# Other places in a hand-written order: step times of the attention stage and 50 moved turns

## The edit

Only the order changes. No instruction is added or removed: both orders have the same 5444 turns. All step tables get other values; a few lines stand here for all:

```diff
 PAIR_STEPS = dict(
-    invert_sums=(8.23, 6.95, 9.18, 8.45),
-    turn_probs=(5.23, 4.33, 2.66, 2.07),
-    values=(8.8, 7.92, 8.73, 8.35),
...
+    invert_sums=(6.57, 6.96, 9.0, 8.51),
+    turn_probs=(3.93, 3.01, 3.47, 2.28),
+    values=(7.55, 8.84, 8.32, 8.66),
...
-QUERIES_LOAD, OUTPUT_LOAD, FOLD_STORE = 6.54, 41.67, 5.15
+QUERIES_LOAD, OUTPUT_LOAD, FOLD_STORE = 3.9, 42.47, 4.28
```

And 50 turns, which the step tables don't reach or reach for all heads alike, are moved by some places in the finished list:

```diff
-ORDER = [turn for turn in whole_order() if turn != PAUSE]
+SHIFTS = {
+    ('fold_out', 0): 7, ('halves', 7): -2, ('fold_out', 4): -8, ('transpose_latents', 11): 4,
...
+    ('split_weights', 0, 1): 2, ('output_add', 15, 2): 8, ('output_add', 15, 5): 2,
+    ('output', 15, 7): 3, ('turn_tile', 2): 2, ('attention_over',): 3,
+    ('split_weights', 1, 0): 3, ('split_weights', 1, 1): -4, ('split_weights', 1, 2): 10,
+    ('moments', 0, range(4, 5)): -3, ('moments', 0, range(5, 6)): -3, ('residual', 4): -1,
...
+    ('down', 5, 13): -4, ('down_part', 15): 2, ('inverse', 2, range(15, 16)): -1,
+}
+
+
+def shifted(turns):
+    return [turns[k] for k in sorted(range(len(turns)), key=lambda k: k + SHIFTS.get(turns[k], 0))]
+
+
+ORDER = shifted([turn for turn in whole_order() if turn != PAUSE])
```

More of the change, by code:

```diff
@@ L44 @@
 TILE_STEPS = dict(
[L45 to L48, removed]
+    minimum=(0.2, -0.65, -0.54, -0.43, -0.89, 0.17, 0.39, -0.15),
+    exponential=(1.8, 0.94, 2.11, 1.54, 0.93, 1.31, 0.42, 1.74),
+    split_high=(3.32, 2.37, 2.26, 1.81, 1.16, 1.4, 1.57, 1.74),
+    split_low=(1.8, 2.01, 2.83, 2.1, 2.29, 1.58, 1.57, 0.74),
 )
 PAIR_STEPS = dict(
-    invert_sums=(8.23, 6.95, 9.18, 8.45),
-    turn_probs=(5.23, 4.33, 2.66, 2.07),
-    values=(8.8, 7.92, 8.73, 8.35),
-    outputs_norm=(9.66, 10.06, 9.24, 9.25),
+    invert_sums=(6.57, 6.96, 9.0, 8.51),
+    turn_probs=(3.93, 3.01, 3.47, 2.28),
+    values=(7.55, 8.84, 8.32, 8.66),
+    outputs_norm=(8.34, 9.63, 9.4, 8.31),
 )
 CHUNK_STEPS = dict(
-    outputs_add=(14.98, 13.21),
+    outputs_add=(17.23, 13.26),
 )
 ROW_STEPS = dict(
-    outputs_turn=(14.61, 14.2),
-    outputs_high=(14.56, 14.28),
-    outputs_low=(14.46, 15.23),
+    outputs_turn=(14.44, 14.03),
+    outputs_high=(14.77, 14.72),
+    outputs_low=(13.72, 14.63),
 )
 QUERY_STEPS = dict(
[L69 to L72, removed]
+    queries=(0.41, 3.67),
+    queries_raw=(0.17, 3.99),
+    queries_swap=(0.99, 4.79),
+    queries_turn=(4.43, 6.88),
 )
 OUTPUT_STEPS = dict(
-    output=(12.97, 15.02, 20.12, 22.27, 28.99, 31.31, 37.63, 38.22),
-    output_add=(13.13, 15.43, 21.15, 23.0, 28.63, 30.85, 37.39, 38.77),
+    output=(12.54, 15.27, 20.32, 23.55, 28.43, 31.29, 36.73, 39.63),
+    output_add=(12.8, 15.24, 21.4, 22.74, 28.63, 31.17, 38.24, 39.21),
 )
 FOLD_STEPS = dict(
-    fold_values=(1.56, 0.95),
-    fold_high=(0.94, 0.98),
-    fold_low=(1.46, 0.41),
-)
-QUERIES_LOAD, OUTPUT_LOAD, FOLD_STORE = 6.54, 41.67, 5.15
-VALUES_LOAD = (3.0, 1.74)
-OUTPUT_STORE = (17.4, 24.37, 25.94, 26.01, 36.32, 37.12, 39.08, 49.46, 1.5)
+    fold_values=(1.03, 0.88),
+    fold_high=(1.03, 1.23),
+    fold_low=(1.43, 0.19),
+)
+QUERIES_LOAD, OUTPUT_LOAD, FOLD_STORE = 3.9, 42.47, 4.28
+VALUES_LOAD = (4.38, 1.66)
+OUTPUT_STORE = (19.03, 23.94, 27.18, 28.69, 34.27, 37.19, 39.5, 47.47, 1.5)
 LAST_OUTPUT = dict(output=(0.0,), output_add=(1.26,))
@@ L723, in whole_order @@
     yield from end
-ORDER = [turn for turn in whole_order() if turn != PAUSE]
+SHIFTS = {
+    ('fold_out', 0): 7, ('halves', 7): -2, ('fold_out', 4): -8, ('transpose_latents', 11): 4,
+    ('halves', 12): -12, ('transpose_latents', 13): 5, ('latents_high', 14): 3,
+    ('split_low', 501): 9, ('split_low', 502): 1, ('output', 14, 2): -6,
+    ('output_add', 14, 5): 5, ('output', 14, 7): -5, ('split_weights', 0, 0): -2,
+    ('moments', 1, range(0, 1)): -5, ('moments', 1, range(1, 2)): -3, ('output_add', 15, 1): 11,
+    ('split_weights', 0, 1): 2, ('output_add', 15, 2): 8, ('output_add', 15, 5): 2,
+    ('output', 15, 7): 3, ('turn_tile', 2): 2, ('attention_over',): 3,
+    ('split_weights', 1, 0): 3, ('split_weights', 1, 1): -4, ('split_weights', 1, 2): 10,
+    ('moments', 0, range(4, 5)): -3, ('moments', 0, range(5, 6)): -3, ('residual', 4): -1,
+    ('residual', 5): -1, ('gate_up', 1, 0, 0): 4, ('down', 0, 2): -7, ('turn_tile', 6): 2,
+    ('turn_tile', 7): 2, ('down', 0, 3): -1, ('down', 1, 2): 5, ('down', 1, 3): 7,
+    ('gate_up', 0, 1, 1): -4, ('moments', 0, range(12, 13)): -2, ('gate_up', 0, 2, 1): -2,
+    ('down', 5, 2): 5, ('down', 5, 3): 5, ('gate_up', 4, 2, 0): 2, ('down', 5, 7): 2,
+    ('down', 5, 10): 5, ('down', 5, 11): 5, ('down_part', 14): 1, ('down', 5, 12): -2,
+    ('down', 5, 13): -4, ('down_part', 15): 2, ('inverse', 2, range(15, 16)): -1,
[3 more added lines that the diff above has]
+ORDER = shifted([turn for turn in whole_order() if turn != PAUSE])
 UNIT = {turn[1:]: n for n, turn in enumerate(t for t in ORDER if t[0] == "gate_up")}
```

## The program it belongs to

```python
x = x + layernorm(attention(layernorm(x)))
x = x + layernorm(feed_forward(layernorm(x)))
```

```python
kv = x @ wkv_a.T
scores = (einsum('bshd,bthd->bhst', q_nope, k_nope) + einsum('bshd,btd->bhst', q_pe, k_pe)) * scale
out = einsum('bhst,bthd->bshd', softmax(causal(scores)), v).reshape(b, s, NH * V_DIM) @ wo.T
```

## Where the time went without the edit

| what | value |
|---|---|
| median of three runs | 1637.36 us |
| the profiled execution | 1637.05 us |
| its span, first to last instruction | 1635.2 us |
| mean granted clock of TensorE | 0.985 of full speed |
| busy: PE, DVE, ACT, POOL | 94%, 68%, 68%, 58% |
| DMA | 268.85 MB, nearly all on one queue |
| prologue, attention, feed-forward | to about 93, to about 1225, to the end |

### Its profile

The page is one execution under the profiler, slowest core; times in us unless marked ns, Lnnn a source line. Parts: engine busy times, 40 slices in busy tenths (PEclk is TensorE's granted clock), DMA queues, the critical chain, the costliest instruction groups (busy, mean ns, idle before and its releaser), DMA issues.

```text
span 1635.2 us, 30457 instructions
## 1 busy us (share of the span) xinstructions
PE 1534.8 (94%) x10720; PEld 1282.8 (78%) x10720; DVE 1113.3 (68%) x2509; ACT 1107.0 (68%) x2203; POOL 953.3 (58%) x913
## 2 busy tenths in 40 slices
PE   6878899999999999998999999999986999999997
PEld 5756788778788787887888888888865778888775
DVE  6867778778787787886788788888864432323344
ACT  5677788788787787887888888878856543212134
POOL 2557777677676777777777777877722221111124
PEclk9899999999999999999999999999998999999999
DMA  8659999999999999999999999999987101101022
GB/s 281 233 149 210 185 211 187 205 182 203 211 185 207 179 206 199 193 198 202 182 192 192 181 199 179 197 195 173 199 214 259 59 27 38 40 1 41 1 78 103
DMA packets 661096, 268.85 MB, mean 164 GB/s; under 512 B 608432, under 2 KB 619184, under 8 KB 658768
## 3 DMA queue, kind: packets, MB, share of 16 engines
q1 hardware_dynamic: 660944, 266.90, 76.0%
HBM read 69.70 MB, written 29.36 MB: 61 GB/s over the span
## 4 chain that ended last, share of the span: by engine, by line
PE 73%; ACT 6%; DVE 6%; POOL 5%; DMA 5%; issue 3%; SPq 2%; POOLq 0%; ACTq 0%; DVEq 0%
PE s_ps L1052 20%; PE x_ps L163 16%; PE f_ps L163 13%; PE o_ps L1066 12%; PE fd_ps L163 6%; DMA weff_in<-weff 2%; PE x_ps L1075 2%; DMA qs<-q_raw 1%; POOL qf L1656 1%; POOL q_low L1663 1%; SPq L853 1%; POOL qs L1653 1%; ACT pk L1269 1%; PE x_ps L1083 1%; ACT s_ps L1261 1%
## 5 line engine op out<-in xcount | busy, mean ns | idle before, releaser
L1484 DVE CUSTOM_DVE_ANT_0 s_ps<-s_ps,far_sb 128x512 f32<-128x512 f32 (+7 forms) x512 | 390.8, 764 | 150.3 <-PE s_ps L1052 141.1
L1261 ACT ACTIVATE s_ps<-s_ps,nbias 128x512 f32<-128x512 f32 (+7 forms) x512 | 361.9, 715 | 86.5 <-DVE nbias L1484 86.3
L1497 DVE SCALAR_TENSOR_TENSOR pk<-s_ps,pk 128x512 f16<-128x512 f32 (+7 forms) x512 | 377.1, 753 | 31.7 <-ACT pk L1269 26.3
L1269 ACT ACTIVATE pk<-s_ps 128x512 f16<-128x512 f32 (+7 forms) x512 | 334.6, 654 | 15.1 <-DMA pt<-pk 8.9
L1066 PE MATMUL o_ps<-lat,pt 128*128 128x130 f16 x4608 | 307.4, 220 | 9.0 <-ACT o_norm L1278 8.9
L1066 PEld LDWEIGHTS o_ps<-lat,pt 128*128 128x128 f16 x4608 | 269.5, 97 | 54.2 <-issue 51.1
L1052 PE MATMUL s_ps<-k_high,q_high 128*128 128x512 f32 (+3 forms) x768 | 283.3, 369 | 11.6 <-POOL q_low L1663 7.2
L1653 POOL TENSOR_TENSOR qs<-qs,sin_q 64x512 f32<-64x512 f32 x128 | 164.4, 1284 | 189.8 <-DMA qs<-q_raw 183.5
L1052 PE MATMUL s_ps<-k_low,q_high 128*128 128x512 f32 (+3 forms) x768 | 257.6, 343 | 0.0
L1694 POOL TENSOR_TENSOR mid_low<-mid,mid_high 128x512 fp32r<-128x512 f32 (+1 forms) x44 | 56.8, 1290 | 302.1 <-ACT mid_high L1358 302.1
L1052 PE MATMUL s_ps<-k_high,q_low 128*128 128x512 f32 (+3 forms) x768 | 221.1, 342 | 0.0
(11 more groups left out here) (142 smaller groups left out, 2609.4 us busy)
## 6 DMA issues: line engine op xcount, KB each, us to landing
weff_in<-weff SPq DMA_DIRECT2D x64, 256.0 KB, 3.3
qs<-q_raw SPq DMA_DIRECT2D x256, 64.0 KB, 2.2
weff<-weff_sb SPq DMA_DIRECT2D x8, 1024.0 KB, 5.3
wo_sb<-wo SPq DMA_DIRECT2D x16, 512.0 KB, 4.6
m_fold<-m_in SPq DMA_DIRECT2D x8, 1024.0 KB, 6.7
m_in<-m_fold SPq DMA_DIRECT2D x8, 1024.0 KB, 7.1
xin<-x SPq DMA_DIRECT2D x16, 256.0 KB, 4.2
wqn_sb<-wqn SPq DMA_DIRECT2D x8, 512.0 KB, 6.9
```

Of the source, the lines that this page charges most:

```text
L1261: e.activation(M.scores_of(i), M.scores_of(i), ACT.Exp, bias=M.nbias[:, i % 4:i % 4 + 1], scale=-1.0).then_inc(S.exp)
L1269: e.activation(M.halves_of(i)[:, :, 0, :], M.tiles_of(i), ACT.Copy, scale=P_SCALE).then_inc(S.p_high)
L1484: e.tensor_tensor_reduce(out=s, in0=s, in1=M.far_sb[:, SEQ - width:SEQ], scale=1.0, scalar=3e38, op0=ALU.add, op1=ALU.min, accum_out=M.nbi ...
L1497: e.scalar_tensor_tensor(out=M.halves_of(i)[:, :, 1, :], in0=M.tiles_of(i), scalar=P_SCALE, in1=M.halves_of(i)[:, :, 0, :], op0=ALU.mult, ...
```

## A guess before measuring

PE was taken as the bound, with SP's DMA queue close behind. Gains of 14.5 + 3.8 + 1 - 0.5 + 1.4 = 20.2 us off 1637.05 gave 1617 us, range 1604 to 1634.

## Timing with the edit

Run time went down by 1.5%.

The change takes **1613.05 us** in the median of four runs (1610.10 to 1617.85), the kernel before 1638.76 us beside it (1634.02 to 1640.92). The ratio is 0.9854, with a 95% interval of 0.983 to 0.9877, so 20 to 28 us less. The forecast was 1617 us, the range 1604 to 1634. The profiled execution of the change took 1610.10 us (its span 1608.3), 2.95 us under the median.

The account below looks back on a forecast made before the run.

Parts of the forecast that it names:

- Attention, 14.5 us forecast: All heads: load of weff 10, `values` 5.5 and q_low 2 us gained, new waits 3 us lost.
- The load of weff, 10 us: All heads: issued some 3.9 us earlier, ahead of a swap and a transpose, it wins 10 of 12.0 us of waits.
- `values`, 5.5 us: First sequence: a `values` put ahead of `fold_values` fills PE's wait for ACT's copy of the queries, 5.5 us gained.
- q_low, 2 us gained: Second job's scores, now behind a `values`, wait less for q_low although the swap lands later; ends 7.2 gained, 8 lost.
- New waits on ACT and DVE, 3 us lost: Attention: norm and inverse at other places among the scores' steps; priced by o_norm's 6.3 us wait, 3 us lost.
- First blocks, 3.8 + 1 - 0.5: Feed-forward start: shorter wait for f_tmp gains 3.8 us, less low clock 1 us; waits at attention's end lose 0.5 us.
- The end, 1.4 us: Kernel's end: `down 5,12` ahead of tile 14's six matmuls starts the last chain earlier, 1.4 us gained.
- The sign named for it: Kernel's end: the last `down` of group 5 should be followed by the end within 13 us.
- The prologue and other moved turns: Prologue and later `down`: beside waits under 1 us each, covered by PE's work; taken at nothing, ends 2 us either way.
- SP's bound: Rival: SP's DMA queue becomes the bound, attention gains only 6 to 8 us, time about 1625 us; chance 0.18.
- The late swap: Rival: swap behind the load lands 1.7 us later, POOL becomes the bound, time about 1662 us; chance 0.09.
- Give and take: Rival: new places add as many ACT and DVE waits as they remove, time 1634 us; chance 0.13.

Follow-up runs that it names:

- e2: The kernel before with only the load of weff moved, to step 3.9 instead of 6.54, ahead of a queries_swap and a turn_probs; ratio 0.9988.
- f1: The kernel before with all the new tables of the change but none of its moved turns (SHIFTS empty); ratio 0.9904.
- h1: The change with the load of weff back in its old place (5.9), behind the second queries_swap and the turn_probs after it; ratio 0.9922.
- f2: The kernel before with only the first `values` of each head moved, to 7.55 instead of 8.8, DVE's inverse left in place; ratio 1.0201.
- f4: The change with the load of weff one place later (4.85 instead of 3.9), just behind the second queries_swap; ratio 0.9886.
- f3: The kernel before with the first `values` of each head at 7.55 and the load of weff at 3.9; ratio 1.0198.

## Review

### Why the prediction was right, and where not

**What bounds the kernel.** PE with its idle time: this held. PE ran 102 matmuls more in 615 us. SP close behind fits e2, where q_low, which comes from SP's queue, took over what weff gave back; no run tested SP's queue by itself.

**Attention, 14.5 us forecast.** 15.5 us in the trace, 15.7 (12.6 to 18.8) in f1. Its terms:

- *The load of weff, 10 us.* The wait went as forecast, but the worth of the term is open. Undone in the change it is 11.1 us by the timings, uncertain by 5, and 4.9 us by the trace (h1); on the old tables it is 2.0 us by the timings and 3 to 5 by the trace (e2). In both q_low takes back a large part. That was the failing cover that the forecast named, q_low as what is late next.
- *`values`, 5.5 us.* The wait of the earlier trace rows is gone, so the sign fits, but the term isn't one. f2 shows the edit at 33 us slower without ACT's norm at its new place. For `values`, q_low and new waits together the forecast had 4.5 us. The timings give 15.7 - 11.1 = 4.6, uncertain by 6. The traces give more: with the load in its old place the new tables already have an attention of 1103.9 us (h1), 9 us below the three old ones. So the sum was right, and how much of that was luck in its parts stays open.
- *q_low, 2 us gained.* Wrong: its waits rose from 7.2 to 9.4 us. A `values` does cover it, as the forecast said, while the load stays where it was: 0.3 us are left in h1, none in f2. It is the load ahead of the swap that brings it back: 9.4 us with the load there, 6.5 behind the swap (f4).
- *New waits on ACT and DVE, 3 us lost.* In the trace 2.7 us for pt and 2.7 us more for pk; the wait for o_norm, which it was priced by, stayed at 6.4.

The swap behind the load. The landings of all swaps were 2.2 us in the median; in the change 2.6. One pair behind a load, issued at 688.0 and 688.5 us:

```profile
DMA to landing us min/median/max: 2.5/2.6/2.6
```

The load ahead of it was issued at 687.4 and landed after 3.1 us, at 690.5; the pair landed at 690.5 and 691.1. In the kernel before, the pair at 701.4 us had no load ahead of it:

```profile
DMA to landing us min/median/max: 1.9/2.0/2.0
```

The Trainium skill, "DMA: Bandwidth & Descriptors", section "Queues, rings and completion order", says that a DMA engine's increment of the semaphore lands only after every earlier write of that engine. The prediction took from it that a swap never reports before the load ahead of it, and the trace agrees: in all 43 places of the attention where a pair of swaps is right behind a load, the second swap landed at least 0.3 us after the load. (Both swaps of a pair count on one semaphore, so only the second's landing is firm.) It took 2.8 us in the median, against 2.05 us right behind a transpose. So the price is 0.6 us in the pair shown and 0.8 in the median; it is small beside what the load brings. The 7.3 us that the prediction read as a sign of the rule belong to a swap behind the load of m_in, not of weff; it landed 0.1 us after that load.

**First blocks, 3.8 + 1 - 0.5.** 4.8 us in the trace. The wait for f_tmp went by 8.0 instead of 4, and the `down` put in front waits 3.1 us itself. The term of 1 us for the clock isn't to be seen: from the last `values` to the last ft_ps turn it reads 0.94 before and 0.93 after.

**The end, 1.4 us.** 1.0 us from the last ft_ps turn on, and the same in each of the five kernels with the moves of the end. PE's last matmul begins 9.8 us before the end of the span, 10.7 before the change. The sign named for it was missed narrowly: the last `down` ends 13.6 us before the end, not within 13.

**The prologue and other moved turns, 0 with ends 2 us either way.** This is the step that failed. "PE's work covers them" was argued from waits under 1 us each, and the prologue has longer ones. Above all the term left out the clock: behind ten us with PE a quarter idle it was near half for the next ten. The profile's clock row averages 41 us in a slice and shows 8 there; a window of 10 us shows 0.57. The moves are worth 1 to 4 us. That they act through this stretch is likely, but f3 shows that the old order doesn't always have it.

**The rivals.** SP's bound: in e2 the waits move as it says, in the change the time doesn't. The late swap: there, at 0.6 to 0.8 us of landing and 0.5 us of issue and not 1.7 in all, and mostly covered. Give and take: this is what every larger part of the tables shows by itself, far worse than priced; as a whole they don't.

### What to carry to other kernels

When an order written by hand is changed as a whole, price the whole: a table of places that wins 16 us as a whole lost 33 to 330 us in five of its parts, since each place is right only beside its partners on the other engines. Before moving a step, list who must be done before it (here the norm of the pair before) and what stands behind the engine that waits for it (here the minimum behind the inverse), and move those too. For a long load in a shared queue no rule came out of these runs: ahead of the short swap it made q_low late, ahead of a transpose it made ACT late in one place and not in the other. Try each place, and look at who waits for what is right behind it. And where two kernels are 5 us apart, compare the same stretch of both traces before a timing that is uncertain by 5 us.

### What the runs showed of the hardware

- The granted clock near half for ten us (0.50 to 0.58, that is 1.2 GHz of 2.4 for most of it) came behind ten us with PE a quarter idle in nine of the ten kernels with the old prologue. In the tenth, f3, PE had no idle time in those ten us, the clock read 0.66 there, and 1.00 behind them. With the new prologue the later window was at 1.00 in all four.
- The first scores vary by several us between executions with the same or nearly the same order of turns ahead of them: 93.6 to 97.8 us in ten. A stretch of 5 us in one profile is no measurement of a move there; its own timing is needed.
- Two short DMAs of 64 KB behind one of 256 KB landed 2.5 and 2.6 us after their issue, a pair with no load ahead of it 1.9 and 2.0 us: 0.6 us between them. Over the attention the second of a pair took 2.8 us in the median right behind a load (43 pairs) and 2.05 right behind a transpose (59), and none of the 43 landed before its load.
- A DMA transpose right behind a load of 256 KB took longer in SP's queue than one right behind a swap: 3.56 us in the median in f4 against 2.79 there.
